# Graph passes with deep rings and straight code, and relational attention with one gather and its softmax inside the pass

### What does this kernel compute?

```python
def _gine(x, src, dst, edge_attr, W1, b1, W2, b2, eW, eb, eps):   # 4 layers
    e = edge_attr @ eW + eb
    m = relu(x[src] + e)
    agg = segment_sum(m, dst)
    return relu(((1.0 + eps) * x + agg) @ W1 + b1) @ W2 + b2

# relational attention, R = 8 relations, H = 8 heads of 32
h = x @ W[r].T                       # one projection for each relation
score = leaky_relu(attn_src . h[type, src] + attn_dst . h[type, dst], 0.2)
alpha = softmax of score over the edges of one dst, per head
out[dst] = sum over edges of alpha * h[type, src]
```

### What was edited?

The gather passes are written out as straight code instead of hardware loops. They have 24 buffers of gathered rows, overwritten in place by the message, and freed by the aggregation. The projected row of a node and relation carries its 8 source scores behind its 256 values (264 in all), and the table is laid out by node, then relation. So the gather of source scores ahead of the attention pass is gone. Where the edges are in order, `attend_in_order` computes the softmax inside the pass, for windows of 11 chunks (the last four narrower), with 44 buffers. The adjacency scatters are shared out anew: 170 of them lie in the phase that had the score gathers.

```diff
-            nc.vector.scalar_tensor_tensor(g.hrow[:, some], g.etype[:, some], float(NP), g.src[:, some], ALU.mult, ALU.add)
+            nc.vector.scalar_tensor_tensor(g.hrow[:, some], g.src[:, some], float(R), g.etype[:, some], ALU.mult, ALU.add)
...
+def gather_rows(nc, pool, rows, table, got, gathered, used):
+    for c in range(EC):
+        if c >= RING:
+            pool.wait_ge(used, c - RING + 1)
+        pool.indirect_dma_start(got[:, c % RING, :], None, table,
+                                bass.IndirectOffsetOnAxis(ap=rows[:, c:c + 1], axis=0)).then_inc(gathered[c % RING], 16)
...
+def destination(nc, v, g, hot, c, agg_done, hot_ready):
+    if c >= HOTS:
+        v.wait_ge(agg_done, c + 1 - HOTS)
+    nc.vector.tensor_scalar(hot[:, c % HOTS, :], g.iota_free[:, :], g.dst[:, c:c + 1], None, ALU.is_equal).then_inc(hot_ready, 1)
...
 def gine_edges(nc, g, table, edge_w, acc):
...
-            gather_loop(nc, pool, g.src, table, got, gathered, msg_ready)
+            gather_rows(nc, pool, g.src, table, got, gathered, agg_done)
...
-            lagged(pe, edge, aggregate, 3)
+            for c in range(EC + 3):
+                if c < EC:
+                    if c >= 4:
+                        pe.wait_ge(summed, c - 3)
...
+                if c >= 3:
+                    d = c - 3
+                    pe.wait_ge(hot_ready, d + 1)
+                    if d >= 4:
+                        pe.wait_ge(added, d - 3)
+                    pe.wait_ge(msg_ready, d + 1)
...
-            with act.Fori(0, EC // U) as i:
-                for u in range(U):
-                    act.wait_ge(agg_done, i * U + (u + 1))
-                    act.wait_ge(summed, i * U + (u + 1 + U))
-                    nc.scalar.activation(msg[:, u, :], got[:, u, :], ACT.Relu).then_inc(msg_ready, 1)
+            for c in range(EC):
+                act.wait_ge(summed, c + 1)
+                nc.scalar.activation(got[:, c % RING, :], got[:, c % RING, :], ACT.Relu).then_inc(msg_ready, 1)
...
-            add_loop(nc, v, g, ph, each, add)
+            tiles = Tiles(v, g, ph.name)
+            for c in range(EC + LAG):
+                if c < EC:
+                    tiles.load(c)
+                    destination(nc, v, g, hot, c, agg_done, hot_ready)
+                    v.wait_ge(edge_done, c + 1)
+                    v.wait_ge(gathered[c % RING], 16 * (c // RING + 1))
+                    nc.vector.tensor_tensor(got[:, c % RING, :], got[:, c % RING, :], p_edge[c % 4][:, 0:D], ALU.add).then_inc(summed, 1)
...
 # sends of the adjacency in each phase: (before -> after)
 # gine_mlp 20 -> 4, layernorm of layers 17 -> 6, last one 20 -> 10, rank_tokens 45 -> 30,
 # rgat layernorm 12 -> 6, relation_scores 26 -> 14, weights_of_runs 30 -> gone
...
 def relation_rows(nc, g, score_src, score_dst, scores, xt, wt, h_table):   # was edge_scores
...
-            gather_loop(nc, pool, g.hrow, src_table, got, gathered, got_used)
+            g.adj.send(pool, 170)
...
+                    nc.scalar.copy(rows[:, :, D:FULL], score_src[:, bass.ds(i, 1), :, :].rearrange("p a r h -> p (a r) h")).then_inc(rows_taken, 1)
...
-                    for u in range(b * G, (b + 1) * G):
-                        v.wait_ge(gathered[u], i * 16 + 16)
-                        v.sem_inc(turn, 1)
-                    nc.vector.tensor_tensor(scores[:, bass.ds(i * U + b * G, G), :], s[:, some, :], got[:, some, :], ALU.add)
...
+def attend_in_order(nc, g, o, h_table, scores, acc):
+    W, L, K = Windows.COUNT, Windows.LANES, 8
+    HELD, SUMS = 44, 5
...
+        def _(pool):
+            for c in range(EC):
+                if c >= HELD:
+                    pool.wait_ge(agg_done, c - HELD + 1)
+                pool.indirect_dma_start(got[:, c % HELD, 0:FULL], None, h_table,
+                                        bass.IndirectOffsetOnAxis(ap=g.hrow[:, c:c + 1], axis=0)).then_inc(gathered[c % HELD], 16)
...
+            def chain(w, k):       # VectorE's part of the softmax of window w, in 8 steps spread over window w - 1
+                if k == 0:
...
+                    nc.vector.tensor_tensor(score[:, 0:n, :], scores[:, c0:c0 + n, :], got[:, a:a + n, D:FULL], ALU.add)
...
+                if k == 1:
+                    v.drain()
+                    nc.vector.scalar_tensor_tensor(score[:, :, :], score[:, :, :], 0.2, score[:, :, :], ALU.mult, ALU.max).then_inc(score_ready, 1)
+                if k == 2:
+                    v.wait_ge(turned, w + 1)
+                    nc.vector.tensor_tensor_scan(upto[w % 2][:, :], o.same[:, w, 0:P], p_turned[:, :], 0.0, ALU.mult, ALU.max)
+                if k == 3:
+                    v.drain()
+                    nc.vector.tensor_tensor_scan(peak[:, ::-1], o.same[:, w, 1:P + 1][:, ::-1], upto[w % 2][:, ::-1], 0.0, ALU.mult, ALU.max).then_inc(scanned, 1)
...
+                if k == 7:
+                    v.wait_ge(returned, w + 1)
+                    nc.vector.tensor_tensor(less[:, :, :], score[:, :, :], p_back[:, :].rearrange("p (c h) -> p c h", h=HD), ALU.subtract).then_inc(less_ready, 1)
...
+            for w, (c0, n) in enumerate(spans):
+                for u in range(n):
+                    c = c0 + u
+                    tiles.load(c)
+                    destination(nc, v, g, hot, c, agg_done, hot_ready)
+                    for k in at(w, u):
+                        chain(w + 1, k)
+                    if u == 0:
+                        v.wait_ge(weighted, 2 * w + 2)
+                    m = got[:, c % HELD, 0:D].rearrange("p (h d) -> p h d", h=HD)
+                    nc.vector.tensor_tensor(m, m, got[:, c % HELD, D:FULL].unsqueeze(2).to_broadcast([P, HD, DH]), ALU.mult).then_inc(msg_ready, 1)
+                    if c >= LAG:
+                        add(c - LAG)
...
 def relational_attention(nc, g, i):
...
-        weights_of_runs(nc, g, order, scores, weights)
...
-        attend(nc, g, h_table, weights, acc)
+        with nc.Else():
+            attend_in_order(nc, g, order, h_table, scores, acc)
```

More of the change, by code:

```diff
@@ L1 @@
 from contextlib import ExitStack
+from itertools import accumulate
 import concourse.bass as bass
@@ L30 @@
 LAG = 4
+RING = 24
+HOTS = 8
 LN_EPS = 1e-5
-assert EP * EJ == E and EC * P >= E + T * (P - 1) and EC % U == 0 and U % G == 0
+assert EP * EJ == E and EC * P >= E + T * (P - 1) and EC % U == 0 and U % G == 0 and EC % RING == 0
 class Phase:
@@ L587, in _ @@
             nc.vector.tensor_tensor(adj.place[:, :], spot[:, :], dump[:, :], ALU.add)
+class Windows:
+    widths = [11] * 22 + [8, 6, 4, 4]
+    starts = list(accumulate([0] + widths))[:-1]
+    COUNT, LANES = len(widths), 12 * HD
+    PADS = 13
 class Order:
-    K = 3
-    EK = EC // K
     def __init__(self, sb):
[L597 to L600, removed]
+        W, L = Windows.COUNT, Windows.LANES
+        self.same = sb("same_run", [L, W, P + 1])
+        self.first_run, self.last_run = (sb(n, [L, W, P]) for n in ("first_run", "last_run"))
+        self.joined = sb("joined", [L, W, 2])
         self.unfit = sb("unfit", [1, 1], I32)
@@ L823, in lagged, with __init__, load, of @@
[L823 to L835, removed]
+class Tiles:
+    def __init__(self, eng, g, name):
+        self.eng, self.g, self.now = eng, g, [None, None]
+        self.registers = [[eng.alloc_register(f"{name}_tile{b}_{u}") for u in range(U)] for b in range(2)]
+    def load(self, c):
+        if c % U == 0:
+            b = c // U % 2
+            self.eng.load(self.registers[b], self.g.chunk_tile[0:1, c:c + U])
+            self.now[b] = [self.eng.snap(r, min_val=0, max_val=T - 1) for r in self.registers[b]]
+    def of(self, c):
+        return bass.ds(self.now[c // U % 2][c % U], 1)
@@ L871, in _ @@
             pe.wait_ge(split, 1)
[L873 to L888, removed]
@@ L1728, in gcn_residual, with relation_scores @@
         relu_into(nc, g, z, xn, g.X)
-def relation_scores(nc, g, xt, w, attn_src, attn_dst, src_table, score_dst, o):
+def relation_scores(nc, g, xt, w, attn_src, attn_dst, score_src, score_dst, o):
     S2 = 2 * HD
-    K, EK = Order.K, Order.EK
+    W, L, PADS = Windows.COUNT, Windows.LANES, Windows.PADS
+    sets = [range(a, min(a + 4, W)) for a in range(0, W, 4)]
     with Phase(nc, "rel") as ph:
@@ L1744, in relation_scores, with lanes_of @@
         proj_done, proj_ready, score_done, score_taken = (ph.sem(s) for s in ("proj_done", "proj_ready", "score_done", "score_taken"))
[L1745 to L1752, removed]
+        chunk, lift = ph.sb("chunk", [P, EC + PADS]), ph.sb("lift", [P, EC])
+        spread, turned = ph.sb("spread", [P, EC + PADS, HD]), ph.sb("turned", [L, W, P])
+        drop_sum, near = ph.sb("drop_sum", [L, 3]), ph.sb("near", [L, 2, W])
+        crossed, total = ph.sb("crossed", [L, 2, W]), ph.sb("total", [1, 3])
+        p_key = [ph.ps(f"p_key{b}", [L, 4, P]) for b in range(2)]
+        p_near, p_total = ph.ps("p_near", [L, 2, W]), ph.ps("p_total", [1, 3])
+        chunk_made, keyed, key_turned, key_copied, neared, counted, drops_added = (
```

(99 more changed lines are left out.)

403 lines of the change are left out of this document (191 added, 212 removed).

### Where does the old version spend its time?

The page is one execution under the profiler, slowest core; times in us unless marked ns, Lnnn a source line. Parts: engine busy times, 40 slices in busy tenths (PEclk is TensorE's granted clock), DMA queues, the critical chain, the costliest instruction groups (busy, mean ns, idle before and its releaser), DMA issues. The chain is left out here.

```text
span 5001.7 us, 66979 instructions
## 1 busy us (share of the span) xinstructions
PE 2986.3 (60%) x16584; PEld 2451.0 (49%) x16585; DVE 2257.8 (45%) x6573; ACT 909.3 (18%) x2422; POOL 2091.8 (42%) x2246
## 2 busy tenths in 40 slices
PE   4566656665666566624366533554677937948392
PEld 3455545554555455514345421222666836947382
DVE  7655555554555455553322235666125441134213
ACT  1122222221222122201011101111120012310020
POOL 4355555556555655553454555663110011020212
PEclk8777877877778787766677755776788968979596
DMA  6522222222223222304221101222766718956494
GB/s 175 184 83 82 70 65 82 82 74 60 82 81 74 62 82 82 77 17 165 49 53 44 44 2 55 85 86 63 242 227 226 239 70 281 329 172 215 142 337 140
DMA packets 394658, 597.59 MB, mean 119 GB/s; under 512 B 105798, under 2 KB 279160, under 8 KB 394104
## 3 DMA queue, kind: packets, MB, share of 16 engines
q1 hardware_dynamic: 274744, 357.76, 21.9%
q0 software_dynamic: 97088, 214.27, 15.5%
q10 hardware_dynamic: 22656, 23.54, 1.4%
HBM read 499.63 MB, written 95.75 MB: 119 GB/s over the span
## 5 line engine op out<-in xcount | busy, mean ns | idle before, releaser
L790 POOL DMA_INDIRECT gine_got<-gine_table,src x1056 | 999.8, 947 | 769.9 <-ACT gine_msg L899 413.6
L886 PE MATMUL gine_p_sum<-gine_hot,gine_msg 128*128 128x128 f32 x4224 | 901.1, 350 | 609.7 <-DVE gine_hot L916 283.5
L886 PEld LDWEIGHTS gine_p_sum<-gine_hot,gine_msg 128*128 128x128 f32 x4224 | 760.2, 253 | 751.7 <-ACT gine_msg L899 538.0
L920 DVE TENSOR_TENSOR gine_got<-gine_got,gine_p_edge 128x256 f32<-128x256 f32 x1056 | 436.6, 413 | 669.1 <-remote 281.5
L899 ACT ACTIVATE gine_msg<-gine_got 128x256 f32<-128x256 f32 x1056 | 439.9, 417 | 1301.2 <-DVE gine_got L920 799.3
L927 DVE TENSOR_TENSOR stack_acc<-stack_acc,gine_p_sum 128x256 f32 x1056 | 434.7, 412 | 2.6
L480 POOL DMA_INDIRECT adjacency<-value,place x264 | 289.2, 1095 | 223.2 <-issue 77.1
L877 PE MATMUL gine_p_edge<-gine_w_a,attrs_t 128*128 128x256 bf16 x1056 | 351.7, 333 | 45.8 <-issue 45.8
L878 PE MATMUL gine_p_edge<-gine_w_b,attrs_t 128*128 128x256 bf16 x1056 | 350.3, 332 | 0.0
L916 DVE TENSOR_SCALAR gine_hot<-iota_free,dst 128x128 f32<-128x128 f32 x1056 | 310.6, 294 | 86.3 <-issue 42.7
L1366 PE MATMUL ffn_p_h<-ffn_xt,ffn_w 128*128 128x128 f32 x2864 | 345.9, 279 | 1.6 <-DMA ffn_w<-in_L_ffn_w 0.9
(11 more groups left out here) (402 smaller groups left out, 3537.6 us busy)
## 6 DMA issues: line engine op xcount, KB each, us to landing
gcn_a<-adjacency SPq DMA_DIRECT2D x270, 320.0 KB, 3.7
ffn_w<-in_L_ffn_W SPq DMA_DIRECT2D x74, 1024.0 KB
ffn_w<-in_L_ffn_w SPq DMA_DIRECT2D x60, 1024.0 KB, 6.3
ffn_w<-in_L_ffn_w SPq DMA_DIRECT2D x90, 512.0 KB
adjacency<-zero_row ACTq DMA_DIRECT2D x3, 7200.0 KB, 43.9
gine_got<-gine_table,src POOLq DMA_INDIRECT x1056
h_table<-score_rows SPq DMA_DIRECT2D x15, 1024.0 KB
adjacency<-zero_row SPq DMA_DIRECT2D x1, 7200.0 KB, 28.0
```

The lines of the kernel that those rows point to most:

```text
L790: pool.indirect_dma_start(got[:, u, :], None, table, bass.IndirectOffsetOnAxis(ap=rows[:, c:c + 1], axis=0)).then_inc(gathered[u], 16)
L886: ins = nc.tensor.matmul(p_sum[u % 4][:, half * P:(half + 1) * P], msg[:, u % U, half * P:(half + 1) * P], hot[:, u % U, :], start=True, s ...
L920: nc.vector.tensor_tensor(got[:, u, :], got[:, u, :], p_edge[u % 4][:, 0:D], ALU.add).then_inc(summed, 1)
```

### How fast was the old version?

| what | value |
| --- | --- |
| time, median of three runs | 4963.34 us (4953.61 to 4967.11) |
| the profiled execution's own time | 5003.4 us |
| its span in the trace | 5001.7 us |
| busy: TensorE matmul, VectorE, ScalarE, GpSimd | 2986.3, 2257.8, 909.3, 2091.8 us |
| mean granted TensorE clock | 0.765 of full speed |
| indirect gathers and scatters on GpSimd, graph passes | 1056 of 947 ns |

### Did it help?

Change in run time: -3.0%.

| | before | after |
| --- | --- | --- |
| time, median of the runs beside each other | 4959.21 us (4953.61 to 4967.11) | 4813.93 us (4807.88 to 4816.76) |
| ratio, with its 95% interval | | 0.9704 (0.9686 to 0.9723) |
| span of the profiled execution | 5001.7 us | 4815.1 us |
| a graph pass, first gather's issue to last add | 434, 434, 432, 434 us | 406, 407, 407, 406 us |
| last add of a pass to the next gather's issue | 71 to 75 us | 63 to 65 us |

The lengths of stages run from the start of the first to the end of the last record of a stage. The traced execution of the kernel before took 44 us more than the median, so the differences of the trace add up to 187 us and not to 145; no row says which stages hold the excess. The change saved 145 us; 450 were forecast.

The account below looks back on a forecast made before the run. It took GpSimd's own gather time to bound the graph passes; 325 + 60 + 55 + 30 + 25 = 495 us, less 45 us for overlap, gave 4963 - 450 = 4513 us. Predicted 4510 us, 4390 to 4710 eight times in ten.

Parts of the forecast that it names:

- Four graph passes: Graph-stack gather passes, 1056 chunks: from 1.59 us a chunk to 1.28 us, 325 us saved.
- Straight code and 24 buffers let GpSimd run ahead; what is left is its own 1.20 us: Graph passes: GpSimd's buffer waits go; 1.28 us a chunk taken, as freeing comes later, from the aggregation.
- Two premises: Graph passes: 12-chunk loops leave VectorE idle at their ends; a ring as long as the loop hands those stalls to gathers.
- Gather of source scores replaced by scatters: Stage with row products and destination scores: 32-byte gathers go, 170 adjacency sends replace them on GpSimd; estimated 60 us saved.
- Softmax stage: Separate stage between 2985 and 3045 us, VectorE busy 12 to 16 us per 25: it goes, 55 us saved.
- Attention pass: From 1.60 us a chunk to about 1.4 us, plus an opening wait for twelve gathers: 30 us saved.
- the estimate of 1.4 us of VectorE's work: Attention pass, per chunk: VectorE's operations plus an eleventh of the softmax chain, about 1.4 us.
- Run marks: Rewritten run marks cost about what the dropped score-table writes did.
- Fewer scatters in small phases: Fewer sends in the normalisations and small products: 25 us saved.
- The strongest way to slower: Fetching straight code for 1320 chunks on four engines holds a chunk to 1.85 us: about 5170 us; slower given 0.04.

### Why was the prediction wrong?

The main cause of the measured outcome, 145 us saved where 450 were forecast: the changed stages are held by what their indirect DMAs do to TensorE, and the change removed almost none of that. While GpSimd issues indirect gathers or scatters back to back, TensorE's matmuls start late or their completions come late. After the change a graph pass took 398 us, from the first add of a chunk to the last accumulation. With the gathers replaced by plain loads of the same bytes, in the order of the table, it took 243 us, whether SyncE or GpSimd issued them, and the kernel 4188 and 4193 us against 4814. With indirect DMAs that took the rows in that same order it stayed at 402 us.

- **Four graph passes, forecast 325 us saved, measured 108.** This is the step that failed: "Straight code and 24 buffers let GpSimd run ahead; what is left is its own 1.20 us", taken as 1.28 us a chunk. GpSimd was far ahead before the change already (17.6 us from the issue of a gather to the use of its rows, of the 19.2 us that 12 buffers last), so its wait for a buffer was the mirror of a slow consumer. The sign lay in the profile before: VectorE stood idle 669 us ahead of its add, of which 269 were put down to TensorE and 281 to a releaser called "remote", and only 413 us of GpSimd's idle time were a wait for the relu. The passes went from 434 to 406 us, from the first gather's issue on, which is 1.54 us a chunk (1.47 us in the steady part), and it is still TensorE's product that VectorE waits for. Two premises were wrong as well. The idle time of VectorE was put at the ends of the 12-chunk loops; in the trace before it is spread over all twelve places, 34 to 69 us on each. And GpSimd had no loop to get rid of: `gather_loop` wrote out its 264 gathers before the change, too; only the other three engines' code became straight.
- **Where the 108 us came from.** With 12 buffers instead of 24, and the rest of the change kept, a pass took 388 us (426 before the change, 398 after it, by the first add to the last accumulation) and the kernel 4781 us: the straight code, with messages written in place, saves some 38 us a pass, and the deep ring gives 10 of it back, in the opening burst of 24 gathers, in which TensorE was 2.4 of 12 us busy where it was 9.0 with the short ring. The forecast had credited the two together. Which part of the rewriting gives the 38 us was not tried.
- **Gather of source scores replaced by scatters, forecast 60 us, measured 5.** I saw that GpSimd's place was filled again, and not that this filling stands in TensorE's way. The 170 scatters last 218 us, in which two loop passes of 12 chunks take 128 and 110 us (between the first VectorE instructions of each), and later, with GpSimd silent, one takes 11 to 13 us. With 30 scatters in that stage and the others back where they were, the stage took 298.5 us instead of 482.6 and the kernel 4696 us: sharing out the scatters as the change does costs 118 us.
- **Softmax stage, forecast 55 us saved, measured 51.** This term held.
- **Attention pass, forecast 30 us saved, measured 13 lost** (417 to 430 us). I counted VectorE's operations and GpSimd's issue and left out the wait for TensorE's products in the softmax chain, up to 14.6 us each. With plain loads in place of the gathers of this pass it took 322 us, 1.22 us a chunk, so the estimate of 1.4 us of VectorE's work was rather high, and VectorE was not what set the time.
- **Run marks, forecast to cost nothing, measured 21 us more** (50 to 71 us), with 14 scatters in place of 26. With 26 again they took 86 us, so the rewritten marks alone cost 36 us more, and fewer scatters hide part of it.
- **Fewer scatters in small phases, forecast 25 us, measured 46** in all that lies ahead of the run marks, the graph passes left out. With the old shares back this took 50 us longer. The direction was right, the size too small: these scatters, too, were priced by GpSimd alone.
- **The strongest way to slower, that fetching straight code holds a chunk to 1.85 us, did not happen:** a chunk of the graph passes took 1.54 us, and the same straight code ran at 0.92 us a chunk with plain loads.

By the terms the trace saves 108 + 5 + 51 - 13 - 21 + 46 = 176 us of the 187 between the two spans, which exceed the 145 of the medians because the traced execution before was a long one. Of the rest, a gap of 13 us ahead of the row products went and 4 us around the softmax, and 7 us were lost behind the attention. The price of a scatter or gather was read from the right row (0.95 us, 1.25 to 1.28 us apart), but it was booked to GpSimd alone. Windows such as this one of the kernel before (window, length, busy by TensorE, its weight loads, VectorE, ScalarE and GpSimd, granted clock, DMA share, GB/s) should have raised the question what the other engines wait for: GpSimd issues most of the time, the others stand idle for a third to three quarters of it.

```profile
250.00:300.00 50.00, 33.59 (x196) 28.25 (x196) 28.58 (x98) 13.39 (x33) 30.35 (x33) 0.77 0.28 84
```

The granted clock went with it: 1.00, the 2.4 GHz level, in a window of a graph pass with plain loads, 0.86 in the same window with gathers, 0.50 (1.2 GHz) where TensorE stood beside the scatters. In the graph passes it is the smaller part: in the window from 250 to 300 us TensorE is busy some 0.99 us a chunk with gathers and 0.86 with plain loads, 0.13 us of the 0.55 us between 1.47 and 0.92.

Two things stay open. What inside the chip links an indirect DMA to TensorE was not tried. For the graph passes, the bytes and packets, the order of rows and GpSimd's issuing as such are excluded; for the stage with the scatters, the amount of instructions fetched (two packets in 218 us). And whether pauses between the indirect DMAs would let TensorE go on, at no loss, was not tried either. A hint lies in the kernel before: in the stage of the row products its 264 score gathers went out in twelves, with some 7 us of waiting between (153 us in 22 gaps). That stage took 487 us, about 225 more than the 260 to 265 us left of it after the change when the scatters' own time is taken off. By this estimate a gather cost 0.85 us there, against 1.28 us for each scatter of the block.

### What carries over to other kernels?

When an engine that feeds others by indirect DMAs is busy all the time and nobody else is, don't take its own duration as the limit: replace its DMAs by plain ones of the same bytes in one run, and the length of the stage then says what the indirect form costs the others (here 155 of the 398 us of a graph pass). Before deepening a ring, read from the records how long a buffer lies filled; if that is nearly the whole ring, more buffers buy nothing (here 24 in place of 12 lost 33 us). Scatters that nobody waits for should not lie in one block beside TensorE's products: 140 of them cost 184 us there and about 70 us spread over small phases.

### What did the runs show of the hardware that was not expected?

- Beside back-to-back indirect scatters of 128 elements each (0.97 us, 0.30 us apart, 0.10 MB in 218 us), TensorE started a matmul of 0.59 us once in 2.8 us, and in one stretch of 40 us none, while VectorE was waiting for products of which the last had begun up to 87 us before. During about the first 15 us of the block it still ran at full pace. The Trainium skill, "SBUF — State Buffer", section "Who interferes with whom", says "PE and ACT never wait on anyone." That section is on the ports of SBUF. TensorE stands here all the same, with VectorE and ScalarE idle, so the sentence does not hold for delays of every kind; what delays it isn't shown.
- A plain DMA issued by GpSimd (0.54 us) does no harm, an indirect one (0.95 us) does: passes of 243 and 402 us for the same rows, with the same number of packets (88640 in each kernel) on the same queue. The Trainium skill, "DMA: Bandwidth & Descriptors", section "SWDGE vs HWDGE vs iDMA", puts both among the DMAs whose descriptors GpSimd writes in software; so that property alone does not make the difference seen here.
- In the graph passes it is TensorE's completions that come late, not ScalarE's: a product's semaphore update was recorded 3 us after the matmul's recorded end, while each relu began within 0.04 us of what it waited for. VectorE was slowed once, beside the scatters, where four one-hot writes with no wait between them started 1.4 to 2.1 us apart.
- 24 buffers were slower than 12, by 10 us in each pass of 398: a ring that is filled at one go is itself a burst of indirect DMAs.
